# Four graph layers in one kernel: hidden-state work moved into the first neighbour sum, another order at the end of the third layer, and two sets of work rows in the gates

### What is the reference?

```python
# layer 0: two graph convolutions, norm = dis[row] * dis[col]
h   = relu(segment_sum((x @ W1)[row] * norm, col) + b1)
out = segment_sum((h @ W2)[row] * norm, col) + b2
# layer 1: means over edges, then a gated unit
a = concat(seg_mean((h @ W_in.T + b_in)[src], dst), seg_mean((h @ W_out.T + b_out)[dst], src))
gi, gh = a @ w_ih.T + b_ih, h @ w_hh.T + b_hh
r, z = sigmoid(i_r + h_r), sigmoid(i_z + h_z)
n = tanh(i_n + r * h_n)
out = (1.0 - z) * n + z * h
# layer 2: edge attributes summed by node, then three dense layers
h = concat(x, segment_sum(edge_attr, col), u[batch])
out = leaky_relu(leaky_relu(h @ w1 + b1) @ w2 + b2) @ w3 + b3
# layer 3: two mean aggregations
h = relu(x @ Ws0 + (segment_sum(x[src], dst) * inv_deg) @ Wn0 + b0)
out = h @ Ws1 + (segment_sum(h[src], dst) * inv_deg) @ Wn1 + b1
```

### What was edited?

Three parts. (1) Relu and factor of the first seven chunks are done within the first sum, one chunk behind it, and the W2 products of the first four groups at its third set of counts; the last chunk's relu and factor follow the sum, and the last three groups' products lie in the first chunk of the second sum. The fallback branches repeat this. (2) In the gates, chunks alternate between `tmp` and `gate_more`; z is taken negated (`scale=-1`, negated bias), so that y + h is `2 h + (n - h) * (1 - z)`, three VectorE steps in place of four; the first gate waits for seven of the eight chunks of the sum, the second for the eighth; statistics and some scalings move behind the tanh's input or behind the tanh. (3) In layer 2, the last chunk's second hidden product stands ahead of the sixth result, and lower halves and statistics of the last groups stand behind the leaky step or behind the loop.

```diff
+            gate_more = second_part.enter_context(nc.sbuf_tensor("gate_more", [D, 4, CH], F32))
...
+        gate_sets = (tmp[:, :, :], gate_more[:, :, :])
+        def gate_place(c, k):
+            return gate_sets[c % 2][:, k, :]
...
 # ScalarE
-            rest_of_sum(0)
-            act.wait_ge(s["fm_done"], 1)
             for c in range(NC):
-                nc.scalar.activation(wa[:, chunk(c)], wb[:, chunk(c)], ACT.Relu, bias=cols[:, C_B1:C_B1 + 1]).then_inc(s["fm_kept"], 1)
-            upper_halves(1)
+                widen_set(0, c // 2, c % 2, 1)
+                if c:
+                    act.wait_ge(s["sum_kept"], c)
+                    hidden_state(c - 1, "fm_kept")
+                widen_set(0, c // 2, c % 2, 3)
...
+            act.wait_ge(s["set_d_used"], 24 + 2)
+            upper_halves(1, (0, 1))
+            act.wait_ge(s["sum_kept"], NC)
+            hidden_state(NC - 1, "fm_kept")
+            upper_halves(1, (2, 3))
+            widen_set(1, 0, 0, 1)
+            upper_halves(1, (4, 5, 6))
...
-                if c >= 1:
-                    act.wait_ge(s["gate_y"], c)
-                nc.scalar.activation(tmp[:, 0, :], bank[0][:, 0:CH], ACT.Sigmoid, bias=cols[:, C_BR:C_BR + 1]).then_inc(s["gate_r"], 1)
+                if c >= 2:
+                    act.wait_ge(s["gate_y"], c - 1)
+                nc.scalar.activation(gate_place(c, 0), bank[0][:, 0:CH], ACT.Sigmoid, bias=cols[:, C_BR:C_BR + 1]).then_inc(s["gate_r"], 1)
                 act.wait_ge(s["gates_done"], 4 * c + 2)
-                nc.scalar.activation(tmp[:, 1, :], bank[1][:, 0:CH], ACT.Sigmoid, bias=cols[:, C_BZ:C_BZ + 1]).then_inc(s["gate_z"], 1)
+                nc.scalar.activation(gate_place(c, 1), bank[1][:, 0:CH], ACT.Sigmoid, bias=cols[:, C_BZ:C_BZ + 1], scale=-1.0).then_inc(s["gate_z"], 1)
                 if c == 6:
                     scaled(1, 0)
+                if c == 7:
+                    keep_back(1, 0)
+                act.wait_ge(s["gate_t"], c + 1)
+                nc.scalar.activation(gate_place(c, 3), gate_place(c, 2), ACT.Tanh, bias=cols[:, C_BN:C_BN + 1]).then_inc(s["gate_n"], 1)
+                if c == 5:
+                    deviations(1, 0)
+                if c == 6:
                     scaled(1, 1)
                 if c == 7:
                     scaled(1, 2)
-                    keep_back(1, 0)
...
 # VectorE
+            def early_states(c):
+                look(0, c)
+                if c:
+                    state_times_factor(c - 1, "fm_kept", "fm_more")
+            neighbour_sum(0, wb, then=1, unrolled=True, early=early_states)
             dve.wait_ge(s["sum_kept"], NC)
...
+            lower_halves(1, (0, 1))
+            state_times_factor(NC - 1, "fm_kept", "fm_more")
+            lower_halves(1, (2, 3))
+            conv(1, 0, 0, 2)
+            lower_halves(1, (4, 5, 6))
...
-                nc.vector.tensor_tensor(tmp[:, 0, :], xT[:, chunk(c)], tmp[:, 3, :], ALU.subtract).then_inc(s["dve_w"], 1)
+                nc.vector.tensor_tensor(gate_place(c, 0), gate_place(c, 3), xT[:, chunk(c)], ALU.subtract).then_inc(s["dve_w"], 1)
                 dve.wait_ge(s["dve_w"], landed.next())
-                nc.vector.tensor_tensor(tmp[:, 0, :], tmp[:, 0, :], tmp[:, 1, :], ALU.mult).then_inc(s["dve_w"], 1)
+                nc.vector.tensor_tensor(gate_place(c, 0), gate_place(c, 0), gate_place(c, 1), ALU.mult).then_inc(s["dve_w"], 1)
                 dve.wait_ge(s["dve_w"], landed.next())
-                nc.vector.tensor_tensor(tmp[:, 0, :], tmp[:, 0, :], tmp[:, 3, :], ALU.add).then_inc(s["dve_w"], 1)
-                dve.wait_ge(s["dve_w"], landed.next())
-                nc.vector.tensor_tensor(wa[:, chunk(c)], tmp[:, 0, :], xT[:, chunk(c)], ALU.add).then_inc(s["gate_y"], 1)
+                nc.vector.scalar_tensor_tensor(wa[:, chunk(c)], xT[:, chunk(c)], 2.0, gate_place(c, 0), ALU.mult, ALU.add).then_inc(s["gate_y"], 1)
...
                 if c == 7:
                     scaled(2, 2)
+                leaky(1, c)
+                if c == 7:
                     low_part(2, 3, 0)
-                    low_part(2, 3, 1)
                     statistics(2, 3)
-                    statistics(2, 4)
-                    variances(2, 1)
-                leaky(1, c)
...
+            low_part(2, 3, 1)
+            statistics(2, 4)
+            variances(2, 1)
             low_part(2, 3, 2)
...
 # TensorE
+            def state_tiles(k):
+                g, n = GROUPS[k]
+                for h in range(n):
+                    last = mm(bank[4 + k % 4][:LO, h * D:(h + 1) * D], wa[:, tile_nodes(g + h)], wt["L0_gnn_W2"], start=True, stop=True)
+                return last
+
             def corner_turned(c):
+                for k in range(4):
+                    if chunks_for[k] + 1 == c:
+                        if k == 0:
+                            pe.wait_ge(s["corner_made"], 3)
+                        pe.wait_ge(s["fm_more"], chunks_for[k])
+                        state_tiles(k).then_inc(s["nodes_made"], 1)
...
-            node_tiles(1, lambda o, n: mm(o, wa[:, n], wt["L0_gnn_W2"], start=True, stop=True), "fm_more")
+            def last_tiles(c):
+                if c == 0:
+                    pe.wait_ge(s["fm_more"], NC)
+                    for k in range(4, NGR):
+                        state_tiles(k).then_inc(s["nodes_made"], 1)
...
+                    else:
+                        pe.wait_ge(s["sum_kept"], 3 * NC)
                     input_gates(c, 1, two_sums)
...
-                pe.wait_ge(s["sum_kept"], 3 * NC)
+                pe.wait_ge(s["sum_kept"], 3 * NC - 1)
...
             for c in range(NC + 1):
                 if c + 1 < NC:
                     hidden1(c + 1)
+                if c == NC - 1:
+                    hidden2(c)
                 if c >= 1:
                     if c == 1:
                         wait_scaled(pe, 1, 3)
                     result(c - 1)
-                if c < NC:
+                if c < NC - 1:
                     hidden2(c)
...
                 if c == 7:
-                    for k in (3, 4):
-                        node_group(2, k, "y_made", NC + chunks_for[k])
-            for k in (5, 6):
+                    node_group(2, 3, "y_made", NC + chunks_for[3])
+            for k in (4, 5, 6):
                 node_group(2, k, "y_made", NC + chunks_for[k])
```

More of the change, by code:

```diff
@@ L97, in gnn_program @@
         f_lo_all = sb("f_lo", [D, HI, D], F32R)
+        with ExitStack() as second_part:
+            gate_more = second_part.enter_context(nc.sbuf_tensor("gate_more", [D, 4, CH], F32))
         stage_all = sb("stage", [D, 2 * NP], F32R)
@@ L239, in gnn_program @@
             "dis_split raw_in raw_t raw_kept xt_made xt_kept f_hi_made f_lo_made nodes_made set_d_ready set_d_used set_a_ready "
-            "set_a_used sum_kept fm_done fm_kept fm_more pre_made gate_h norm_t norm_var norm_sd norm_scale norm_za norm_zd "
+            "set_a_used sum_kept fm_kept fm_more pre_made gate_h norm_t norm_var norm_sd norm_scale norm_za norm_zd "
             "norm_back xt_a xt_d g_redo row_made row_kept dis_ready in_ready pads_made y_made "
@@ L499, in general_sources, with general_one_hots @@
                 pool.wait_ge(g_sem(k, "kept"), turn(k) + 1)
-        def general_one_hots(dve, k, taken, keep):
+        def general_one_hots(dve, k, taken, keep, again=None):
             step = 16 if isinstance(GENERAL[k][0], str) else 32
@@ L520, in general_one_hots, with general_products @@
                 dve.wait_ge(g_sem(k, "kept"), turn(k) + 1)
-        def general_products(pe, k, taken, after):
+                if again is not None:
+                    again()
+        def general_products(pe, k, taken, after, again=None):
             source = GENERAL[k][0]
@@ L854, in rest_of_sum, with upper_halves @@
                                 widen_set(q, pair, h, u)
-            def upper_halves(i):
-                for k, (g, n) in enumerate(GROUPS):
+            def upper_halves(i, groups=range(NGR)):
+                for k in groups:
+                    g, n = GROUPS[k]
                     act.wait_ge(s["nodes_made"], (1, 2)[i == 4] * NGR + k + 1)
@@ L894, in _, with hidden_state @@
             act.wait_ge(s["w_in"], 14 * 16)
-            rest_of_sum(0)
-            act.wait_ge(s["fm_done"], 1)
+            taken = flag_of(act)
+            def hidden_state(c, done):
+                nc.scalar.activation(wa[:, chunk(c)], wb[:, chunk(c)], ACT.Relu, bias=cols[:, C_B1:C_B1 + 1]).then_inc(s[done], 1)
             for c in range(NC):
-                nc.scalar.activation(wa[:, chunk(c)], wb[:, chunk(c)], ACT.Relu, bias=cols[:, C_B1:C_B1 + 1]).then_inc(s["fm_kept"], 1)
-            upper_halves(1)
+                widen_set(0, c // 2, c % 2, 1)
[3 more added lines that the diff above has]
+                widen_set(0, c // 2, c % 2, 3)
+            with act.If(taken):
+                act.wait_ge(s["g_kept"], 2)
+                for c in range(NC - 1):
```

(71 more changed lines are left out.)

7 lines of the change are left out of this document (1 added, 6 removed).

### Where does the old version spend its time?

How to read it: one execution, slowest core, us unless ns; L and a number is a source line. 1 busy time by engine, 2 the same in 40 slices (tenths; PEclk the granted TensorE clock), 3 DMA queues, 4 the chain that set the end, 5 groups by cost and what they waited for, 6 DMA issues and landing times.

```text
span 818.6 us, 18498 instructions
## 1 busy us (share of the span) xinstructions
PE 716.1 (87%) x7630; PEld 640.1 (78%) x7630; DVE 585.3 (71%) x885; ACT 330.6 (40%) x594; POOL 25.5 (3%) x44
## 2 busy tenths in 40 slices
PE   4476776888889998999989998779969999999994
PEld 2366766888889998899979995445549998799994
DVE  6999999999776678778777764667576454145554
ACT  0365554666653224322462232363333332332243
POOL 4700000000000000000000000000000000000000
PEclk9777989999879999999999999989989999999998
DMA  4455677767530000000000000000000000000001
GB/s 104 136 136 160 180 213 204 190 186 211 143 84 1 1 1 1 1 1 1 2 22 1 1 1 2 0 14 0 1 26 1 0 0 1 1 1 1 1 26 54
DMA packets 48320, 43.14 MB, mean 53 GB/s; under 512 B 25989, under 2 KB 30759, under 8 KB 48167
## 3 DMA queue, kind: packets, MB, share of 16 engines
q1 hardware_dynamic: 35660, 39.80, 17.3%
q10 hardware_dynamic: 11932, 0.81, 1.0%
q0 software_dynamic: 640, 1.29, 0.5%
HBM read 39.08 MB, written 2.00 MB: 50 GB/s over the span
## 4 chain that ended last, share of the span: by engine, by line
PE 66%; DVE 16%; SPq 8%; issue 4%; ACT 2%; DMA 2%; DVEq 0%; ACTq 0%
PE bank L1823 21%; PE bank L1824 21%; SPq L583 3%; SPq L575 3%; PE bank L2024 2%; SPq L580 2%; DVE early L1119 2%; PE bank L1740 2%; PE bank L1756 2%; PE bank L2032 2%; PE bank L1885 1%; DVE early L1124 1%; PE bank L2075 1%; PE bank L2076 1%; PE bank L1744 1%
## 5 line engine op out<-in xcount | busy, mean ns | idle before, releaser
L1823 PE MATMUL bank<-stage,f_hi 125*128 125x392 f32 x1000 | 348.6, 349 | 2.5 <-issue 2.3
L1824 PE MATMUL bank<-stage,f_lo 125*128 125x392 f32 x1000 | 342.3, 342 | 0.0
L1202 DVE CAST stage<-counts 125x2352 fp32r<-125x2352 uint8 x120 | 164.4, 1380 | 80.8 <-PE bank L1824 80.7
L846 ACT ACTIVATE stage<-counts 125x1568 fp32r<-125x1568 uint8 x80 | 108.1, 1351 | 227.2 <-PE bank L1824 224.8
L1823 PEld LDWEIGHTS bank<-stage,f_hi 125*128 125x128 f32 x1000 | 189.8, 190 | 4.1 <-issue 2.4
L1824 PEld LDWEIGHTS bank<-stage,f_lo 125*128 125x128 f32 x1000 | 189.7, 190 | 0.6
L1740 PE MATMUL bank<-early 128*128 128x125 bf16 x625 | 76.8, 241 | 31.3 <-issue 24.0
L802 ACT ACTIVATE counts<-bank 125x500 uint8<-125x500 f32 (+1 forms) x157 | 81.2, 595 | 43.0 <-PE bank L1744 39.8
L1740 PEld LDWEIGHTS bank<-early 128*128 128x128 bf16 x625 | 68.2, 111 | 33.6 <-issue 33.6
L1119 DVE TENSOR_TENSOR early<-tmp 128x5000 bf16<-128x5000 bf16 (+1 forms) x32 | 86.4, 2700 | 1.4 <-PE bank L1744 1.4
L1744 PE MATMUL bank<-early 128*128 128x75 bf16 x625 | 76.2, 218 | 2.3 <-issue 2.1
(11 more groups left out here) (248 smaller groups left out, 848.1 us busy)
## 6 DMA issues: line engine op xcount, KB each, us to landing
wb<-in_edge_attr SPq DMA_DIRECT2D x95, 256.0 KB, 3.2
rowb<-in_edge_attr SPq DMA_DIRECT2D x30, 256.0 KB, 3.3
wa<-in_x SPq DMA_DIRECT2D x12, 125.0 KB
out<-wl SPq DMA_DIRECT2D x6, 250.0 KB
tmp<-in_dst SPq DMA_DIRECT2D x63, 4.0 KB, 2.9
tmp<-in_dst ACTq DMA_DIRECT2D x62, 4.0 KB, 2.8
eaT<-eaT SPq DMA_DIRECT2D x1, 784.0 KB, 6.0
wb<-in_L_gnn_w_ih SPq DMA_DIRECT2D x1, 384.0 KB, 3.4
```

What stands on the lines that cost most here:

```text
L846: nc.scalar.activation(set_buffer(u, m), counts[:, SETS[u][0]:sum(SETS[u]), chunk(c)], ACT.Copy).then_inc(s["set_a_ready"], 1)
L1202: nc.vector.tensor_copy(set_buffer(u, m), counts[:, SETS[u][0]:sum(SETS[u]), chunk(pair * 2 + off)]).then_inc(s["set_d_ready"], 1)
L1823: mm(bank[h][:, 0:CH], f_hi[:, first + k, :], rhs[:, k, :], start=(first + k == 0), stop=False)
L1824: last = mm(bank[h][:, 0:CH], f_lo[:, first + k, :], rhs[:, k, :], start=False, stop=(first + k == HI - 1))
```

### What were the times without the change?

| what | value |
|---|---|
| time, median of 3 | 818.76 us (818.02 to 819.24) |
| profiled execution | 820.66 us, its span 818.6 us |
| TensorE (PE) busy | 716.1 us, 87% |
| VectorE (DVE) busy | 585.3 us, 71% |
| ScalarE (ACT) busy | 330.6 us, 40% |
| share of the chain that ended last | PE 66%, DVE 16%, ACT 2% |
| matmuls of the five sums (L1823, L1824) | 348.6 and 342.3 us, overlapping each other |
| mean granted TensorE clock | 0.941 |

### Did it help?

Change in run time: -1.1%.

The changed kernel takes 810.55 us (median, 809.25 to 811.62) against 819.0 us (818.02 to 819.37) for the kernel before: 8.5 us less, ratio 0.989 (95% interval 0.9872 to 0.9908), which is 7.5 to 10.5 us less. It is faster, but less so than forecast: 804 us was predicted, and 810.55 us lies above the range's upper end of 809.5 us.

What follows compares the result with a forecast made beforehand. TensorE's chain of waits was taken to set the end. Savings of 2.4 + 10.4 + 3.3 = 16 us, less 1 us for overlooked waits, gave 804 us, range 798.5 to 809.5; faster 0.95.

Steps and rivals of the forecast that it cites:

- The first part, forecast to save 2.4 us: Between the two sums: of 11.4 us, moved tiles cost 4.1 and 2.3 us and waiting 2.6 us, leaving 2.4 us saved.
- 16 tiles: First sum: 16 of the 25 W2 tiles, at 0.26 us each, add 4.1 us inside it.
- nine: Second sum: the other nine W2 tiles, moved inside it, add 2.3 us.
- about 2.1 us of waiting: Between the sums: TensorE's wait for the last factor and the first two halves, about 2.1 us, stays.
- The gates, forecast to save 10.4 us: Gates: with two sets of work rows TensorE's own pace rules, 3.95 or 4.5 us against 5.13 us per chunk; 10.4 us saved.
- the five undisturbed steps: Gates: five chunk steps without disturbance, at TensorE's own pace, save an estimated 5.4 us.
- the last chunks: Gates, chunks 5 to 7: scaling and statistics now sit behind the urgent steps, saving some 4 us.
- the earlier start: Start of the gates: beginning earlier saves about 1 us.
- The end of the layer, forecast to save 3.3 us: Layer's end: last hidden product goes ahead, norm work goes later; 3.3 of 6.8 idle us saved, postponed norms holding the fourth sum.
- The margin: Whole kernel: 1 us taken off the summed saving of 16 us for overlooked waits.
- The counter-argument: Gates: TensorE at half clock after short idle, 22 us lost over eight chunks, 6 us saved elsewhere, 835 us; slower 0.03.

### Why was the prediction wrong?

The change saves 8.5 us (819.0 to 810.55 us) where 15 us were forecast. Most of what it does save comes from the gates (7.7 us alone), the rest from the end of the third layer (2.5 us alone). The main cause of the shortfall, 3 to 4 of the missing 6.5 us, is the first part, the hidden-state work moved into the first neighbour sum: by itself it saves nothing (820.65 us against 820.0 us, ratio 0.9999 to 1.0021) where 2.4 us were forecast, because its gain is eaten by TensorE running at half clock, 2.9 us in two stretches of the profile, and by a flag read that delays the first sum, 1.2 us. The next cause is the gates, which save 2 to 3 us less than forecast.

1. **The first part, forecast to save 2.4 us.** The forecast's terms for the work were right: the gap between the sums shrank by 8.6 us (11.78 to 3.19); 16 tiles cost 3.8 us inside the first sum (80.22 us with the flag read put back, less 76.45 us before; 4.1 forecast), and nine cost 2.3 us inside the second (81.29 us where no matmul ran slowly, less 78.98 us before; 2.3 forecast); -8.6 + 3.8 + 2.3 is 2.5 us saved. The step that failed is that the sum stopped there. It let about 2.1 us of waiting stay between the sums (2.85 us measured) and put its price in clock at nothing. Behind those 2.85 us TensorE ran some ten matmuls 0.33 us apart in place of 0.18, and ten more behind a wait of 1.80 us in the next chunk. With four products of no use put into the gap, which stayed as long, both stretches were gone and the two sums took 165.85 us in place of 168.79 us: 2.9 us, more than the whole forecast gain; the time fell to 807.75 us. For the first stretch this is shown, since it was gone in all four kernels with such products and there in all six whose 2.85 us stood unfilled. For the second the cause is open: with the same four products and the flag read put back it was there again (two sums 166.21 us, 808.6 us), behind the same wait. The kernel before has no slow matmul in its two sums; there the half clock falls on the W2 tiles in the gap (granted clock 0.50 from 323 to 325 us), which took 5.53 us for 32 matmuls and 2.31 us for the next 18.

2. **The flag read, overlooked by the prediction.** The change reads the fallback flag on ScalarE ahead of the first sum. ScalarE idled 1.04 us there, TensorE waited for its first widened set, and with the read put back behind the sum's work the first sum took 80.2 us and not 81.4 us. It is one line of the change that moved up, and it was not priced.

   The 2.5 us saved in item 1, less 2.9 us for the clock and 1.2 us for the flag, make a loss of 1.6 us, which is what the two traces show (167.21 to 168.79 us).

3. **The gates, forecast to save 10.4 us.** The mechanism was right: with a second set of work rows TensorE's six products, 3.95 us, with four transposes 4.41 us, rule the period in place of the 5.13 us round through ScalarE and VectorE. The sizes: 5.0 us in the five undisturbed steps (5.4 forecast); 4.5 us in the last chunks (4 forecast), of which 1.15 us is luck, since the same transposes and products behind TensorE's idle time took 5.30 us after and 6.45 us before, at clocks of 0.68 and 0.55; nothing from the earlier start (1 forecast), since with the old wait put back the first product came no later; and 1.1 us given back in the dense layers, because ScalarE's scaling now stands behind the last tanh and the copy that TensorE waits for stands behind it. With the scaling ahead of the tanh that stretch fell from 44.7 to 43.8 us. By the traces of the whole change 8.4 us are left; alone, the second part saved 7.7 us (820.0 to 812.31 us).

4. **The end of the layer, forecast to save 3.3 us.** It saved 2.5 us alone (820.0 to 817.5 us), 2.8 us by the traces: the fourth sum starts 4.9 us sooner behind the dense layers and then takes 2.1 us longer, waiting for halves that are made later. The size was right within what can be measured, the reason only in part. The forecast took all of it from idle time; idle time over both stretches fell only from 6.8 to 6.0 us, and the other 2.0 us are that the same matmuls ran at a higher clock (TensorE busy 89.65 us at 0.95 before, 87.67 us at 0.98 after). That is luck.

5. **The margin.** One microsecond was taken off the sum for overlooked waits. The misses add up to 6 to 7 us: 3 to 4 in the first part, 2 to 3 in the gates, and under 1 at the end. The upper end of the range was 5.5 us from the forecast, and the misses all pointed one way.

6. **The counter-argument** was that TensorE would fall to half clock after a short idle time and stay there through the gates, at 835 us. The fall did come, in the second sum, where it ended after about ten matmuls each time and cost 3 us. It came in the gates too, in the last chunk alone and there before the change as well. With the change it cost 1.7 us in one profile and nothing in another (5.30 and 3.61 us for the same work, the second with the first gate's old wait put back). That is far from 22 us. The Trainium skill, "TensorE: Matmul & The Clock Gate", section "A second HAM failure mode: psum-queue depth-cycling", tells of a kernel whose short idle spells between groups of matmuls make the clock swing between its two levels; the traces here agree, with 2.85 us and 1.80 us of idle time ahead of the two slow stretches, though the second wait had a slow stretch behind it in only five of eight profiles.

### What carries over to other kernels?

When work is moved out of a gap of TensorE, price what is left of the gap: here a wait of 2.85 us between two dense stretches cost 1.5 us more in half-clock matmuls behind it, and filling it with products that nobody reads gave that back. Look for every line of a diff that lands ahead of a stage's first instruction, a flag read as much as an operation, since a delay there has no slack to hide in (1.04 us of idle ScalarE cost the sum 1.17 us). And when post-processing is moved behind an urgent step, follow the engine's program one step further to see what now stands behind it.

### What did the runs show of the hardware?

- Idle time and clock don't go together one to one. In profiles of the two sums, idle times of 2.85 us came with slow matmuls behind them each time they stood unfilled, but one of 2.38 us did not in one kernel and did, for six matmuls, in another; a wait of 1.80 us did in five kernels and did not in three. Waits of 1.44 or 1.45 us at that place never did (eight profiles), but in the changed kernel's fourth sum ten slow matmuls stand behind a wait of 1.18 us.
- A slow stretch in these sums was six to eleven matmuls at 0.33 us in place of 0.18 us and cost about 1.5 us: the second sum took 84.22 us with two of them, 82.81 us with one, 81.29 us with none, where its tiles stood alike.
- Reading a flag from memory into a register, with nothing to wait for, kept ScalarE idle 1.04 us.
- ScalarE's table load took 1.28 us when it went from tanh to the square root, as "ScalarE activation tables: per-element evaluation and per-set limits" of the Trainium skill has it in its section "What a function is on this engine" (1283 ns). It stood in the chain behind the last tanh (537.40 us in the changed kernel), and the next function started right behind it (538.70 us).
- Stages repeat within 0.1 us between kernels where nothing in them was changed and the clock was the same (the fifth sum took 84.80 us in nearly every profile), while the start of the first sum moves by 3 us. A gain of 1 us is read from the stage and not from the time.
